# Context keys split into two loads and computed later, attention transpositions first, and VectorE subtracting maxima in the cross-attention

**Trace summary.** How to read it: one execution, slowest core, us unless ns; L and a number is a source line. 1 busy time by engine, 2 the same in 40 slices (tenths; PEclk the granted TensorE clock), 3 DMA queues, 4 the chain that set the end, 5 groups by cost and what they waited for, 6 DMA issues and landing times.

```text
span 82.4 us, 1707 instructions; the slowest of 8 cores (77.9 to 82.4 us)
## 1 busy us (share of the span) xinstructions
PE 70.8 (86%) x636; PEld 60.6 (74%) x636; DVE 32.6 (40%) x92; ACT 34.2 (42%) x141; POOL 15.4 (19%) x23
## 2 busy tenths in 40 slices
PE   4999604999999799999988999899993898998980
PEld 4897304999879699986766997399832796997960
DVE  2004960033536403489983005416459330071160
ACT  0602794020330402398982421114599715802600
POOL 7970000000001000015592001000054600020000
PEclk9999996557999999999999999999999999999999
DMA  1999999999999999840000000000000000000001
GB/s 16 248 215 284 292 276 299 312 291 305 340 323 296 272 303 277 242 145 0 0 0 0 8 0 0 0 0 0 8 0 0 0 0 0 8 0 0 0 0 40
DMA packets 6441, 9.89 MB, mean 120 GB/s; under 512 B 705, under 2 KB 5025, under 8 KB 6434
## 3 DMA queue, kind: packets, MB, share of 16 engines
q1 hardware_dynamic: 6240, 9.60, 40.2%
q10 hardware_dynamic: 194, 0.20, 1.0%
HBM read 9.71 MB, written 0.08 MB: 119 GB/s over the span
## 4 chain that ended last, share of the span: by engine, by line
PE 64%; DMA 14%; DVE 6%; POOL 5%; ACT 4%; issue 3%; SPq 1%; DVEq 0%
PE bank L245 22%; DMA wk<-in_wk 14%; PE bank L374 12%; PE bank L292 7%; PE bank L324 5%; PE bank L280 5%; POOL probs L834 5%; ACT probs L553 3%; PE bank L255 3%; PE bank L303 3%; PE bank L406 2%; PE bank L386 2%; PE bank L529 2%; PE bank L427 2%; DVE ntail L744 2%
## 5 line engine op out<-in xcount | busy, mean ns | idle before, releaser
L553 ACT ACTIVATE probs<-bank,nmax 128x77 f32<-128x77 f32 (+1 forms) x52 | 16.9, 368 | 4.7 <-DVE nmax L660 4.7
L834 POOL TENSOR_TENSOR probs<-probs,recip 128x512 f32<-128x512 f32 (+1 forms) x10 | 8.6, 869 | 22.3 <-DVE recip L673 22.3
L553 ACT ACTIVATION_READ_ACCUMULATOR probs<-bank,nmax 128x1 f32 x52 | 12.1, 233 | 0.0
L292 PE MATMUL bank<-second,probs 128*77 128x128 f32 (+1 forms) x60 | 10.2, 307 | 2.2 <-POOL probs L834 2.2
L292 PEld LDWEIGHTS bank<-second,probs 128*77 128x77 f32 (+1 forms) x60 | 7.8, 166 | 4.4 <-issue 4.1
L245 PE MATMUL bank<-first_k,wk 128*128 128x96 f32 x40 | 7.1, 336 | 4.0 <-DMA wk<-in_wk 4.0
L374 PE MATMUL bank<-nT,w 128*128 128x128 f32 x80 | 10.0, 280 | 0.0
L245 PEld LDWEIGHTS bank<-first_k,wk 128*128 128x128 f32 x40 | 6.7, 252 | 4.4 <-issue 4.4
L374 PEld LDWEIGHTS bank<-nT,w 128*128 128x128 f32 x80 | 9.2, 192 | 0.5
L660 DVE TENSOR_REDUCE nmax<-bank 128x4 f32<-128x308 f32 (+3 forms) x17 | 7.7, 492 | 2.7 <-PE bank L280 2.5
L838 POOL TENSOR_TENSOR rstd<-ve,half 128x1 f32<-128x1 f32 x3 | 1.7, 551 | 35.1 <-DVE ve L731 35.1
(11 more groups left out here) (99 smaller groups left out, 92.4 us busy)
## 6 DMA issues: line engine op xcount, KB each, us to landing
w<-in_w SPq DMA_DIRECT2D x5, 640.0 KB, 10.8
wo<-in_wo SPq DMA_DIRECT2D x2, 800.0 KB, 13.3
wk<-in_wk SPq DMA_DIRECT2D x1, 1280.0 KB, 11.3
wv<-in_wv SPq DMA_DIRECT2D x1, 1280.0 KB, 17.1
w<-in_w SPq DMA_DIRECT2D x1, 400.0 KB, 7.0
second<-in_second SPq DMA_DIRECT2D x1, 384.0 KB, 6.3
first_k<-in_first_k SPq DMA_DIRECT2D x2, 128.0 KB, 3.4
tails_qk<-in_tails SPq DMA_DIRECT2D x4, 64.0 KB, 7.9
```

Source lines behind the costliest of these rows:

```text
L292: done = nc.tensor.transpose(dst[0:keys, j * TOK:j * TOK + TOK], probs[:, g, j * keys:j * keys + keys], ident)
L553: done = nc.scalar.activation(probs[:, g, c], bank("S", a, tile)[:, j * keys:j * keys + keys], ACT.Exp, bias=nmax[:, a, g, first + j:first ...
L834: nc.gpsimd.tensor_tensor(p, p, recip[:, a, g, :].unsqueeze(2).broadcast_to([128, 4, keys]), ALU.mult).then_inc(norm_done, 1)
```

**Old kernel.**

- time, median of 2 runs: 83.21 us (83.03 to 83.39)
- the profiled execution: time, span of its slowest core (7): 84.21 us, 82.4 us
- spans of cores 0 to 7: 80.9, 80.7, 80.6, 81.3, 77.9, 81.1, 79.7, 82.4 us
- granted clock of cores 0 to 7, mean: 0.958, 0.958, 0.979, 0.958, 1.000, 0.958, 0.979, 0.959
- busy in core 7: PE 70.8, ACT 34.2, DVE 32.6, POOL 15.4 us
- chain that ended last, shares: PE 64%, DMA 14%, DVE 6%, POOL 5%, ACT 4%

**Computes.**

```python
def reference(x, context):                 # x 8 x 128 x 160, context 77 x 256 per element
    # layer 0: cross-attention, 20 heads of 8
    x = softmax(q0 @ k0.T * 8**-0.5) @ v0 @ wo0 + bo0 + x
    # (the object, other and ip contexts are slices of the context behind its 77 rows: empty here)
    # layer 1, 20 heads of 64
    x = x + attention(ln1(x), ln1(x), wq1, wk1, wv1, wo1)          # self-attention, "1"
    x = x + attention(ln2(x), context, wq2, wk2, wv2, wo2)         # cross-attention, "2"
    a, gate = split(ln3(x) @ w1 + b1)
    return (a * gelu(gate)) @ w2 + b2 + x
```

**Modification.** The load of the cross-attention's key weights is split in two; the first half stays in its place of the queue and the second goes behind the weights of self-attention's queries and keys. On TensorE no key product stands any longer between the transpositions of attention 0: two runs of four products of zeros stand there, and the fifth group is transposed ahead of all `heads0`. Key blocks 0 to 4 come behind attention 0's output, blocks 5 and 6 between transpositions of self-attention, and 7 to 9 behind its output. Of the context values, part 0 moves from behind self-attention's output to behind the scores of cross-attention, and part 1 from there to between its second and third transposition. In cross-attention VectorE subtracts the maxima of groups 1 and 3 and sums their exponentials, and ScalarE takes each of these groups in one instruction instead of four with their four sums. Banks and copies are dealt out anew to match.

```diff
-WARM_UP, WARM_KEYS, WARM_AFTER_A2 = 6, 2, 10
-
-
-SUBTRACTED = (1, 3)
+WARM_UP, WARM_KEYS, WARM_TURNS, WARM_AFTER_A2 = 6, 2, 4, 10
+
+
+SUBTRACTED = ((0, 1), (0, 3), (2, 1), (2, 3))
...
-        ((0, 1, 2, 6, 7), [("S", 0, g) for g in range(GROUPS)]), ((3, 5), [("CV",), ("K2", 0)]),
...
-        ((4, 3, 0, 1, 4), [("T", 0, g) for g in range(GROUPS)]), ((2, 6, 7), [("AV", 0, 0), ("RT",), ("OUT", 0)]),
-        ((3,), [("K2", 1)]), ((0, 1), [("LT", 0), ("LTT", 0)]),
+        ((0, 1, 2, 6, 7), [("S", 0, g) for g in range(GROUPS)]), ((3,), [("CV",)]),
+        ((4, 3, 0, 1, 5), [("T", 0, g) for g in range(GROUPS)]), ((2, 6, 7), [("AV", 0, 0), ("RT",), ("OUT", 0)]),
+        ((3,), [("K2", 0)]), ((0, 1), [("LT", 0), ("LTT", 0)]),
...
-        ((6, 1), [("V2", 2), ("V2", 0)]), ((0, 3), [("LT", 1), ("LTT", 1)]),
+        ((6, 1), [("K2", 1), ("V2", 2)]), ((0, 3), [("LT", 1), ("LTT", 1)]),
         ((2, 4, 5, 7), [("Q2", n) for n in range(4)]),
-        ((0, 3, 6, 1, 2, 4), [("S", 2, n) for n in range(2 * PAIRS)]), ((5,), [("V2", 1)]),
-        ((7, 0, 3, 6, 2), [("T", 2, g) for g in range(GROUPS)]), ((1, 5, 7), [("AV", 2, n) for n in range(PAIRS)]), ((4,), [("OUT", 2)]),
-        ((0, 3), [("LT", 2), ("LTT", 2)]), ((1, 2, 5, 6), [("F", n) for n in range(4)]), ((4,), [("F2",)]),
+        ((0, 3, 6, 1, 2, 4), [("S", 2, n) for n in range(2 * PAIRS)]), ((5, 7), [("V2", 0), ("V2", 1)]),
+        ((0, 3, 6, 1, 2), [("T", 2, g) for g in range(GROUPS)]), ((5, 7, 0), [("AV", 2, n) for n in range(PAIRS)]), ((4,), [("OUT", 2)]),
+        ((3, 6), [("LT", 2), ("LTT", 2)]), ((1, 2, 5, 7), [("F", n) for n in range(4)]), ((4,), [("F2",)]),
...
-            sp.dma_start(wk2[:, :, :], d["wk2"].rearrange("(c p) n -> p c n", p=128)).then_inc(ld_wk2, 16)
+            def load_keys(part):
+                cols = slice(128 * K2_PARTS[part][0], 128 * (K2_PARTS[part][-1] + 1))
+                sp.dma_start(wk2[:, :, cols], d["wk2"].rearrange("(c p) n -> p c n", p=128)[:, :, cols]).then_inc(ld_wk2[part], 16)
+
+            load_keys(0)
             sp.dma_start(x_in[:, :], d["x"]).then_inc(ld_x, 16)
...
                     load_tail(j, tails_qk, r, col, 128 * first, 128 * count)
                 load_w1(j)
+            load_keys(1)
             for n in range(4):
                 load_tail(WV1, tails_v, n, 0, n * V1N, V1N)
...
-                    pe.wait_ge(ld_wk2, 16)
+                    pe.wait_ge(ld_wk2[part], 16)
...
                         done.then_inc(*fills("K2", part))
...
             free("CV")
             pe.wait_ge(ld_second, 16)
             products(bank("CV")[0:CTX, 0:DIM], [(ctxT[:, c, 0:CTX], wv0[:, c, :]) for c in range(2)]).then_inc(*fills("CV"))
-            context_keys(range(0, 2))
             turn(0, 0)
             turn(0, 1)
-            context_keys(range(2, 4))
+            pe.wait_ge(*is_drained("CKT"))
+            warm(WARM_TURNS, place[("CQT",)][0])
             turn(0, 2)
-            context_keys(range(4, 5))
             turn(0, 3)
+            warm(WARM_TURNS, place[("CQT",)][0])
+            turn(0, 4)
+            residual(0)
             pe.wait_ge(*is_drained("CV"))
             free("AV", 0, 0)
-            heads0((0, 1))
-            turn(0, 4)
+            heads0((0, 1, 2))
             turn_reciprocals()
-            residual(0)
-            heads0((2, 3, 4)).then_inc(*fills("AV", 0, 0))
-            context_keys(range(5, 6))
+            heads0((3, 4)).then_inc(*fills("AV", 0, 0))
             pe.wait_ge(divided0, 1)
             products(bank("OUT", 0)[:, 0:DIM], [(o0[:, :], wo0)], False, False)
             pe.wait_ge(*is_drained("AV", 0, 0))
             products(bank("OUT", 0)[:, 0:DIM], [(o0_tail[:, :], wo0_tail)], False, True).then_inc(*fills("OUT", 0))
-            context_keys(range(6, MB))
+            context_keys(K2_PARTS[0])
             turn_normalised(0)
...
             scores(1, 2)
             self_values(range(4))
-            for g in range(GROUPS):
-                turn(1, g)
+            turn(1, 0)
+            turn(1, 1)
+            turn(1, 2)
+            context_keys(range(5, 6))
+            turn(1, 3)
+            context_keys(range(6, 7))
+            turn(1, 4)
             residual(1)
             for pair in range(PAIRS):
                 heads(1, pair)
             for pair in range(PAIRS):
                 output(1, pair)
+            context_keys(range(7, MB))
             context_values(2)
-            context_values(0)
             turn_normalised(1)
 
             ten_tails(WQ2, 1, "Q2", tails_q2)
...
                 ten_mains(WQ2, 1, "Q2", n, 0)
             for pair in range(PAIRS):
                 scores(2, pair)
-            context_values(1)
+            context_values(0)
             turn(2, 0)
             turn(2, 1)
+            context_values(1)
             turn(2, 2)
...
             def exps(a, g):
                 keys = KEYS[a]
+                if (a, g) in SUBTRACTED:
+                    act.wait_ge(*is_drained("S", a, g))
+                    nc.scalar.activation(probs[:, g, 0:4 * keys], probs[:, g, 0:4 * keys], ACT.Exp).then_inc(exp_done, 1)
+                    return
                 act.wait_ge(max_done, nth(a, g))
...
             turned(0, 1)
-            turned(0, 3)
+            turned(0, 4)
             act.wait_ge(*is_filled("RT"))
             nc.scalar.activation(spread_t[:, :], bank("RT")[:, 0:TOK], ACT.Copy)
             nc.scalar.activation(spread_t_tail[:, :], bank("RT")[0:TAIL, TOK:2 * TOK], ACT.Copy).then_inc(*drains("RT"))
+
             context_keys(0)
-
-            context_keys(1)
             normalised(0)
             queries("P", 0, slice(0, 4))
...
             for pair in range(PAIRS):
                 heads(1, pair)
-            context_values(2)
+            context_keys(1)
 
             normalised(1)
             queries("Q2", 1, slice(3, 5))
-            context_values(0)
+            context_values(2)
             for g in range(GROUPS):
                 exps(2, g)
             turned(2, 2)
             heads(2, 0)
+            turned(2, 3)
             turned(2, 4)
             heads(2, 1)
...
-            def subtract_maximum(g):
-                dve.wait_ge(max_done, nth(0, g))
+            def subtract_maximum(a, g):
+                dve.wait_ge(max_done, nth(a, g))
                 nc.vector.tensor_tensor(probs[:, g, 0:4 * CTX].rearrange("p (j n) -> p j n", n=CTX),
-                                        bank("S", 0, g)[:, 0:4 * CTX].rearrange("p (j n) -> p j n", n=CTX),
-                                        nmax[:, 0, g, :].unsqueeze(2).broadcast_to([128, 4, CTX]), ALU.add).then_inc(*drains("S", 0, g))
+                                        bank("S", a, g)[:, 0:4 * CTX].rearrange("p (j n) -> p j n", n=CTX),
+                                        nmax[:, a, g, :].unsqueeze(2).broadcast_to([128, 4, CTX]), ALU.add).then_inc(*drains("S", a, g))
+
+            def sums(a, g):
+                dve.wait_ge(*exps_done(a, g))
+                nc.vector.tensor_reduce(total[:, a, g, :], probs[:, g, 0:4 * CTX].rearrange("p (j n) -> p j n", n=CTX), AX.X, ALU.add).then_inc(summed, 1)
 
             def reciprocals(a, g):
-                for tile, first, n in tiles_of(g):
-                    dve.wait_ge(*is_drained("S", a, tile))
+                if (a, g) in SUBTRACTED:
+                    dve.wait_ge(summed, SUBTRACTED.index((a, g)) + 1)
+                else:
+                    dve.wait_ge(*exps_done(a, g))
                 nc.vector.reciprocal(recip[:, a, g, :], total[:, a, g, :]).then_inc(recip_done, 1)
...
             for g in range(GROUPS):
                 maximum(0, g)
-                if g in SUBTRACTED:
-                    subtract_maximum(g)
-            sums0(1)
+                if (0, g) in SUBTRACTED:
+                    subtract_maximum(0, g)
+            sums(0, 1)
             turned(0, 0)
             turned(0, 2)
-            sums0(3)
+            sums(0, 3)
+            turned(0, 3)
             spread_reciprocals()
-            turned(0, 4)
             divide_heads0()
             normalise(0)
             normalised_tail(0)
...
             queries("Q2", 0, slice(0, 3))
             queries("Q2", 2, slice(5, 8))
             queries("Q2", 3, slice(8, 10))
-            maximum(2, 0)
-            maximum(2, 1)
+            for g in range(GROUPS):
+                maximum(2, g)
+                if (2, g) in SUBTRACTED:
+                    subtract_maximum(2, g)
             reciprocals(2, 0)
-            maximum(2, 2)
+            sums(2, 1)
             reciprocals(2, 1)
-            maximum(2, 3)
-            maximum(2, 4)
-            context_values(1)
+            context_values(0)
             reciprocals(2, 2)
             turned(2, 0)
+            sums(2, 3)
             reciprocals(2, 3)
             turned(2, 1)
+            context_values(1)
             reciprocals(2, 4)
-            turned(2, 3)
             normalise(2)
```

(50 more changed lines are left out.)

**Forecast.** The prediction took TensorE, working in a fixed order of instructions, to bound the kernel. For the slowest core 83.21 - 6.0 + 1.6 = 78.8 us, 79.0 us allowing for a dipping clock; range 77.5 to 81.5 us.

**Outcome.** Faster: a run takes 4.3% less time than it did.

The changed kernel took 80.48 us (median; 84.15 us for the kernel before in the same comparison); the ratio is 0.957, 95% interval 0.944 to 0.969. Repeated on another chip it took 78.90 us against 83.72 us, ratio 0.946 (0.925 to 0.967). One execution at 115.12 us, with all cores at a mean clock of 0.57 to 0.67, is a disturbance that no other showed; its cause is not known.

A forecast was written before the change was run, and what follows sets the result against it.

The forecast's parts named there:

- The strongest counter-case: Attention 0: clock falls anyway while TensorE awaits exponentials; 1.5 us gain cancelled by cross-attention, about 83.2 us; within 2% 0.13.
- The first term: Attention 0: without the key-weight wait, the normalised sum is transposed at about 21.4 us, 6.0 us sooner than in core 7.
- The second term: Cross-attention starts its third group 2.0 us later, shorter work behind self-attention's output returns 0.4 us: 1.6 us added.
- a core whose clock still dips: Allowance on the slowest core's sum, raising the forecast from 78.8 to 79.0 us.

**Why the prediction was right.**

**The main cause, 5.9 us in the median core and 6.8 in the slowest, in attention 0.** The prediction said that TensorE's wait for the key weights, and the low clock behind it, would both go. They did. From the value products of attention 0 to the transposition of its normalised sum, core 7, the slowest, took 18.59 us before and 11.82 after; the median core went from 17.76 to 11.8. The runs take this apart. At the full clock the old order took 11.66 us plus the wait, which cores with and without zeros in the wait agree on (13.81 us with 2.15 us idle; 13.89 us plus the rest of the wait where zeros filled 2.23 us). Core 0 waited 3.57 us and took 17.76, core 7 waited 3.98 us and took 18.59: in these two the wait is 3.6 to 4.0 us and the clock at half of full speed 2.5 to 2.95 us. In all seven cores that lost the clock the wait is 2.90 to 4.07 us, the clock 1.6 to 3.0 us, and the wait always the larger part. With zeros in the wait and nothing else changed, the kernel took 82.41 us against 83.72. Putting the key products and the wait back between the transpositions of the changed kernel, with the load in one piece and the zeros left out, and all behind attention 0 as changed, made it 1.7% slower than the kernel before (86.12 us against 83.70). Changing the order of attention 0 alone, in the kernel before, gave 81.46 us against 83.70.

**What holds attention 0 now.** The changed kernel needs 0.16 us more than 11.66. That is a balance in core 7: 20 key products, 2.23 us, left the stretch; 0.62 us of waiting for the first exponentials and 1.79 us of zeros came in. TensorE has nothing to gain there any more until the last exponential is done: without the zeros the stretch is only 0.26 us shorter, and TensorE waits three times for ScalarE instead.

**The clock.** Seven cores of the kernel before waited 2.9 us or more, fell during the wait or within 0.7 us behind it to 0.50 of full speed, which is 1.2 GHz, and stayed there for 3.4 to 6.8 us; core 4, which waited 2.15 us, stayed at 2.4 GHz. With zeros in the wait no core of the profiled execution fell there. The Trainium skill's page "TensorE: Matmul & The Clock Gate", section "Part 1: The HAM clock gate", says that the throttled clock is the default and that activity releases it, with these two levels; the trace agrees. The strongest counter-case, that the clock would fall all the same while TensorE waited for exponentials, did not come: it stood at 1.00 in attention 0 in every core, and without the zeros as well, where the waits are 0.49 to 0.64 us.

**The first term was too small.** The prediction put the normalised sum at 21.4 us; core 7 had it at 20.4. It let the fifth transposition start when the last exponential ends and gave 8.2 us from there to the normalised sum: the 10.9 us that core 4 took from its first key product on, less 2.7 us for the 20 key products that leave. Measured are 6.83 us (13.57 to 20.40). Twenty key products cost 2.23 us, the difference between 12.65 us from the first transposition to the normalised sum with all key products behind the output and 10.42 us with half of them there. And the transpositions of the first four groups, 1.84 us from start to start in core 4, are over in the new order when the last exponential ends; they were not taken off. With both, 10.89 - 2.23 - 1.84 = 6.82 us. The zeros gave some of that back: the fifth transposition starts 0.54 us after the last exponential ended at 13.03 us.

**The second term was too large, and in part elsewhere.** The prediction allowed 2.0 us more in cross-attention, for value products and two subtractions on VectorE, and 0.4 us less behind self-attention's output. The shorter filling there did bring 0.41 us (5.40 us from the first output product to the next transposition, then 4.99). Cross-attention lost 0.93 us, not 2.0: its third transposition came 1.26 us later, and about 0.3 us of that was made up behind it. Undoing VectorE's subtraction alone brought back 0.57 us; the first reciprocal is held up by the two subtractions ahead of it. The other 0.36 us are put down to the value products between the second and the third transposition, by what is left: 1.88 us of them went into a place where TensorE had waited 0.86 us for GpSimd, and without the subtraction the third transposition is still 0.69 us later than before. What the prediction missed is 0.65 us in self-attention, where the sixth key block (block 5) waits between transpositions. Core 7's timeline before and after:

```profile
40.87 1.59 PE L292 MATMUL bank<-second,probs 128*128 128x128 f32 x12
42.83 0.63 PE L292 MATMUL bank<-second,probs 128*128 128x128 f32 x4 [0.37 <-POOL probs L834]
...
44.96 2.40 PE L324 MATMUL bank<-probs_t,v 128*64 128x128 f32 x40
```

```profile
33.81 1.59 PE L298 MATMUL bank<-second,probs 128*128 128x128 f32 x12
36.10 0.69 PE L251 MATMUL bank<-first_k,wk 128*128 128x96 f32 x4 [0.69 <-DVE probs_t L713]
36.62 0.60 PE L298 MATMUL bank<-second,probs 128*128 128x128 f32 x4
...
38.55 2.40 PE L330 MATMUL bank<-probs_t,v 128*64 128x128 f32 x40
```

From the first transposition to the first product with the values it is 4.09 us before and 4.74 after. The key block has been given the PSUM bank of the second transposition, so it waits 0.69 us until VectorE has copied that out, while the fourth transposition stands behind it in order.

**The sum, and where luck came in.** For core 7 it is -6.77 us in attention 0, +0.19 us up to self-attention's normalised sum and +0.94 us in cross-attention, -5.64 us for the three stages; the prediction had -4.4. A later stretch at a clock of 0.81, some 15 us long, took 2.04 us of that back in the slowest core (self-attention's stage 27.52 us instead of 25.48); the prediction allowed 0.2 us for a core whose clock still dips. What is left, 3.60 us, fits the measured 84.15 - 80.48 = 3.67 us. So the forecast gain came near because two misses went opposite ways: more was gained in the stages than forecast, and an unforeseen stretch of low clock took it away. Of the 1.5 us between the predicted 79.0 and the measured 80.48 us, 0.5 is the smaller gain and 0.9 the starting value, 83.21 us from two executions, where ten gave 84.15. Of the executions around 80 us on this chip all but one had a core at a mean clock of about 0.964, as that long stretch gives; the one without such a core took 79.36 us. On a chip without any such stretch the kernel took 78.90 us. What decides whether a core gets it stays open.

**What to carry to other kernels.**

On an engine that works in order, independent work that is meant to fill a wait must not itself wait for a load: here the transpositions of two groups stood behind key products whose weights were 2.2 to 4.1 us away, and in the seven cores that lost the clock the half speed added between half and nine tenths to the price of the wait. Put such fillers where their data have long landed and where the chain really waits, as behind attention 0's output, where TensorE without them stood idle for 1.88 us and four of eight cores lost the clock once more. And before work is moved from one engine to a second, see what the chain wants of the second next: two subtractions on VectorE relieved ScalarE and held up the reciprocal that everything waited for, at a price of 0.57 us; the kernel without them was the fastest measured on its chip, 78.80 us.

**What the hardware showed beyond that.**

The changed kernel's cores 4 and 5 ran at a clock of 0.81 from about 31 to 47 us, cores 0 to 3 for 6 to 7 us of that, cores 6 and 7 not at all. Windows of core 5 ahead of it, in it and behind it:

```profile
21.00:31.00 10.00, 9.57 (x126) 8.87 (x124) 3.94 (x9) 4.80 (x20) 0.69 (x1) 1.00 1.00 311
32.00:46.00 14.00, 13.61 (x103) 11.77 (x100) 4.99 (x14) 6.51 (x27) 4.12 (x4) 0.81 0.28 82
47.00:75.00 28.00, 26.22 (x253) 21.70 (x252) 12.40 (x38) 12.66 (x44) 4.51 (x7) 1.00 0.00 1
```

TensorE was busy for 96% of the 10 us from 21 to 31 us, so this is no fall after idle time. The Trainium skill's page "TensorE: Matmul & The Clock Gate", in its note on the peak-current limiter, gives a third level of 13/16, that is 0.8125, to which a limit of peak current takes a whole die once three of its cores run dense products. The level agrees with the 0.81 here; that it is this limit, no run here shows. For the whole die the measurement decides otherwise: cores 4 and 5 had it while 6 and 7 of the same die stood at 1.00. It was also absent on the chip where the kernel was repeated, and its length differs by execution. A busy TensorE from the start is not enough for it: with the order of attention 0 alone changed, on the first chip, all cores ran at the full clock up to 59 us and none had it.

The clock also fell to half after much shorter waits than the first one, in some cores and not in others. With the key products put back between attention 0's transpositions it fell in four cores behind 1.88 us idle ahead of the layer norm's transposition, which cost 1.6 us in three of them and 3.2 in one. With the order of attention 0 alone changed it fell in cross-attention behind waits of 0.59 and 0.86 us between short transpositions, where four cores lost 1.6 us each and four, with the same waits, nothing; the kernel before had the same two waits in all cores and no core fell there.
